# Two macaron transformer layers on one core: x's first tiles as four transfers, 48 identity turns ahead, GpSimd's first split behind the tokens; in the block attention a token rest and a value tile moved

## The chip, the core and the metric

The kernel runs on one core of a Trainium2 chip. The core has TensorE (PE; its weight loads are listed as PEld), VectorE (DVE), ScalarE (ACT), GpSimd (POOL) and SyncE (SP), which only issues transfers here. They run side by side and wait for each other through semaphores. The metric is device time in microseconds of one execution, the median of three runs. The profile comes from one further execution; its clock starts at the core's first instruction.

## What is computed

2048 tokens of width 512 (8 sequences of 256) go through six blocks, each with a layer normalisation ahead and a residual behind:

```
x = x + 0.5 * _L0_ffn_ref(_layernorm(x, axis=-1), ...)
x = x + _L0_attn_ref(_layernorm(x, axis=-1), ...)
x = x + 0.5 * _L0_ffn_ref(_layernorm(x, axis=-1), ...)
x = x + 0.5 * _L1_ffn_ref(_layernorm(x, axis=-1), ...)
x = x + _L1_attn_ref(_layernorm(x, axis=-1), ...)
x = x + 0.5 * _L1_ffn_ref(_layernorm(x, axis=-1), ...)
```

L0's feed-forward: `silu((x @ Wg.T) * ag) * ((x @ Wu.T) * au) @ Wd.T * ad`, with 1376 hidden units. L0's attention, the block attention of this document: a convolution over three tokens gives q, k and v of width 128; in blocks of 128 tokens 16 heads of 64 attend causally; then two projections. L1 is a feed-forward with low-rank additions and an attention over blocks of 64 tokens; neither is touched.

## The kernel before

**Numbers in two parts.** Each float32 operand is split into a high part in the form that TensorE multiplies fast and a rest (`_hi`, `_lo`). A product is three matmuls: hi x hi, lo x hi, hi x lo. GpSimd splits weights, ScalarE writes the high parts of activations, VectorE their rests.

**Feed-forward.** x stays in SBUF as 16 tiles of 128 x 512 and is worked on in four groups of four tiles. The 1376 hidden units are eleven blocks `m` of 128 (the last 96). A block is 24 matmuls for gate and up (`ffn_gate_up`, L227) and 12 for down (`down`, L244), the down part two blocks behind. Before a group, VectorE makes statistics (`bn_stats`, L322), aggregates (L329), GpSimd computes rstd (L162, L164), VectorE normalises into `xn`, a buffer of two tiles (L340), TensorE turns the tiles (L212), ScalarE copies the turned tiles as high parts (L287), VectorE writes rests (L348).

**Weights of a pass.** SP loads tiles gate, up, down of block 0, then of block 1 and so on into two stage buffers (`ffn_load`, L155), each load waiting until the split before last is done (`w_split`). GpSimd splits each tile in two instructions (`ffn_pool`, L188 and L190). TensorE's block `m` waits for its gate and up to be split.

**Opening.** SP issues x's group 0 as one transfer, identity, mask, parity, four scale loads and `ad`, then the weight tiles. ScalarE issues the other three groups of x once the first up tile has landed. VectorE waits for all constants, x's first group and all scales, halves `ad` (L405), and then does group 0. GpSimd splits the first gate tile right behind rstd.

**Block attention.** `attn0_loop` runs steps `(i, c)`, `c` = 0 to 3, for sequence `i`; each engine has its own `step` with an order written by hand, the engines stay in step by semaphores. A step holds work of several sequences: query and key products for three units ahead, scores two ahead, turned probabilities of this unit, weighing of the last one. Step 0 has two of the next sequence's three convolutions (36 matmuls each), step 1 the third; steps 2 and 3 turn the token tiles of the sequence after that. On PE, `step` in step 0 calls scores, `convolve(i + 1, 0)`, `weigh`, `values`, `convolve(i + 1, 1)`, `join`. Convolutions, token tiles and `project` share PSUM bank 7, queries, keys and values share bank 5, so each waits until the one before has been read. On DVE, step 2 has residual, sums and reciprocals of one unit (L1004, L1006), mask of another (`masked`, L991), the rest of the token tile (`token_rests`, L978), maxima (L998). Probabilities go scores (PE), mask and maxima (DVE), shift (POOL, L616), exponential (ACT, L912), sums and reciprocal (DVE), normalise (POOL, L621), turn (PE, L778). Up to sequence 2 the steps also carry merges of L1's low-rank weights (`merges`, PE L1719 and L1722, DVE L1734).

**End.** SP stores each group of x, 1 MB, when its four residuals are done (L1834).

## Time and profile before

| | us |
|---|---|
| median of 3 runs (2324.9 to 2327.5) | 2325.54 |
| the profiled execution | 2326.58 |
| its span | 2324.6 |
| PE busy | 2244.0 (97%) |
| DVE, ACT, POOL busy | 1016.7, 717.0, 768.2 |
| chain that ended last | PE 86%, DVE 7%, issue 3%, ACT 2%, POOL 1% |

The span runs from the first to the last instruction on the core; the execution is 2.0 longer than it. Matmuls overlap, so their durations add up to more than the time between their starts, and PE's share says little; the chain and the waits tell where the end is set. The block attention lies between about 395 and 785 us of the span. The mean granted TensorE clock is 0.993 of full speed.

### The profile page before, as it was taken

Reading aid. Unit: us, or ns where it says so; the run is one execution under the profiler, and the core shown is the slowest. Engines: PE = TensorE matmul, PEld = TensorE weight load, DVE = VectorE, ACT = ScalarE, POOL = GpSimd, SP = SyncE. Lnnn points to the kernel's source line nnn. Section 1 sums busy time; section 2 is a strip of 40 time slices with the busy share of each in tenths; the row PEclk is TensorE's granted clock in tenths of the full one; section 3 lists DMA queues with packets and bytes.
Section 4 is the critical chain, followed back from the end, with each engine's and each line's share of the span. In section 5 each row is a group of like instructions: output and inputs, shape, how many; then the busy total and the mean of one; then the engine's idle time right before and its main releaser. Section 6 shows DMA issues by size and latency. Waiting matters only on the chain.

```text
span 2324.6 us, 35994 instructions
## 1 busy us (share of the span) xinstructions
PE 2244.0 (97%) x13942; PEld 1857.7 (80%) x13942; DVE 1016.7 (44%) x2530; ACT 717.0 (31%) x1548; POOL 768.2 (33%) x670
## 2 busy tenths in 40 slices
PE   6999999999999899999999999989999998999999
PEld 5888887887888688888888888878878786888887
DVE  2233243565656523323322223377777775232221
ACT  1112111344445312211111111156666663112111
POOL 5500042233434760002710002357666667600000
PEclk9999999999999999999999999999999999999999
DMA  5200022421000230001300000100000002200000
GB/s 162 74 0 0 0 55 75 137 73 49 1 0 1 60 88 1 1 0 28 99 25 0 0 0 23 50 2 2 2 3 2 2 2 61 77 19 18 0 19 18
DMA packets 39717, 71.24 MB, mean 31 GB/s; under 512 B 5248, under 2 KB 7040, under 8 KB 39584
## 3 DMA queue, kind: packets, MB, share of 16 engines
q1 hardware_dynamic: 38000, 66.28, 9.6%
q10 hardware_dynamic: 1584, 3.15, 0.4%
q8 instruction: 89, 1.46, 0.3%
q14 instruction: 44, 0.36, 0.1%
HBM read 56.76 MB, written 12.65 MB: 30 GB/s over the span
## 4 chain that ended last, share of the span: by engine, by line
PE 86%; DVE 7%; issue 3%; ACT 2%; POOL 1%; DMA 0%; DVEq 0%; SPq 0%; POOLq 0%; ACTq 0%
PE ps L227 41%; PE ps L244 20%; PE ps L687 7%; PE ps L1290 4%; PE ps L1328 3%; PE ps L1313 2%; PE ps L1299 2%; PE ps L1344 2%; PE ps L212 1%; DVE sb_a_p L1548 1%; PE ps L1361 1%; PE ps L1722 1%; DVE sb_a_sums L1004 1%; PE ps L765 1%; POOL sb_a_p L621 1%
## 5 line engine op out<-in xcount | busy, mean ns | idle before, releaser
L227 PE MATMUL ps<-sb_ffn_xT_hi,sb_ffn_gate_hi 128*128 128x512 f32 (+1 forms) x704 | 275.6, 392 | 2.8 <-DVE sb_ffn_xT_lo L348 2.8
L244 PE MATMUL ps<-sb_ffn_down_hi,sb_ffn_hT_hi 128*128 128x512 f32 (+1 forms) x704 | 276.6, 393 | 0.0
L227 PE MATMUL ps<-sb_ffn_xT_lo,sb_ffn_gate_hi 128*128 128x512 f32 (+1 forms) x704 | 275.0, 391 | 0.0
L227 PE MATMUL ps<-sb_ffn_xT_hi,sb_ffn_gate_lo 128*128 128x512 f32 (+1 forms) x704 | 274.8, 390 | 0.0
L244 PE MATMUL ps<-sb_ffn_down_hi,sb_ffn_hT_lo 128*128 128x512 f32 (+1 forms) x704 | 274.3, 390 | 0.0
L227 PE MATMUL ps<-sb_ffn_xT_hi,sb_ffn_up_lo 128*128 128x512 f32 (+1 forms) x704 | 274.2, 389 | 0.0
L227 PE MATMUL ps<-sb_ffn_xT_lo,sb_ffn_up_hi 128*128 128x512 f32 (+1 forms) x704 | 274.2, 389 | 0.0
L244 PE MATMUL ps<-sb_ffn_down_lo,sb_ffn_hT_hi 128*128 128x512 f32 (+1 forms) x704 | 274.1, 389 | 0.0
L227 PE MATMUL ps<-sb_ffn_xT_hi,sb_ffn_up_hi 128*128 128x512 f32 (+1 forms) x704 | 274.0, 389 | 0.0
L302 ACT ACTIVATE sb_ffn_hT_hi<-sb_ffn_act 128x512 fp32r<-128x512 f32 (+1 forms) x176 | 111.2, 632 | 523.1 <-DVE sb_ffn_act L361 523.1
L361 DVE SCALAR_TENSOR_TENSOR sb_ffn_act<-ps,sb_ffn_act 128x512 f32<-128x512 f32 (+1 forms) x88 | 60.8, 691 | 430.8 <-PE ps L227 430.8
L361 DVE SCALAR_TENSOR_TENSOR sb_ffn_act<-ps,sb_ffn_au,sb_ffn_act 128x512 f32<-128x512 f32 (+1 forms) x88 | 66.0, 750 | 392.8 <-PE ps L227 391.3
L162 POOL TENSOR_SCALAR sb_ffn_var_eps<-sb_ffn_mv 128x4 f32<-128x4 f32 x16 | 3.2, 197 | 690.1 <-DVE sb_ffn_mv L329 689.7
L364 DVE TENSOR_TENSOR sb_ffn_hT_lo<-sb_ffn_act,sb_ffn_hT_hi 128x512 fp32r<-128x512 f32 (+1 forms) x176 | 136.1, 773 | 122.8 <-ACT sb_ffn_hT_hi L302 122.8
L1240 POOL TENSOR_TENSOR sb_a_p<-sb_a_p,sb_a_recip 128x512 f32<-128x512 f32 (+1 forms) x128 | 185.2, 1468 | 2.7 <-DVE sb_a_recip L1563 2.6
L227 PEld LDWEIGHTS ps<-sb_ffn_xT_hi,sb_ffn_gate_hi 128*128 128x128 f32 (+1 forms) x704 | 130.8, 186 | 33.3 <-DVE sb_ffn_xT_lo L348 3.4
L227 PEld LDWEIGHTS ps<-sb_ffn_xT_hi,sb_ffn_gate_lo 128*128 128x128 f32 (+1 forms) x704 | 130.9, 186 | 30.0
L244 PEld LDWEIGHTS ps<-sb_ffn_down_hi,sb_ffn_hT_lo 128*128 128x128 f32 (+1 forms) x704 | 132.1, 188 | 27.9
L227 PEld LDWEIGHTS ps<-sb_ffn_xT_lo,sb_ffn_gate_hi 128*128 128x128 f32 (+1 forms) x704 | 131.0, 186 | 29.2
L227 PEld LDWEIGHTS ps<-sb_ffn_xT_hi,sb_ffn_up_lo 128*128 128x128 f32 (+1 forms) x704 | 130.4, 185 | 29.5
L227 PEld LDWEIGHTS ps<-sb_ffn_xT_lo,sb_ffn_up_hi 128*128 128x128 f32 (+1 forms) x704 | 130.4, 185 | 29.4
L244 PEld LDWEIGHTS ps<-sb_ffn_down_hi,sb_ffn_hT_hi 128*128 128x128 f32 (+1 forms) x704 | 132.2, 188 | 27.2
(174 smaller groups left out, 4535.8 us busy)
## 6 DMA issues: line engine op xcount, KB each, us to landing
sb_ffn_stage<-in_L_gate SPq DMA_DIRECT2D x20, 256.0 KB, 2.7
sb_ffn_stage<-in_L_up SPq DMA_DIRECT2D x20, 256.0 KB, 2.7
sb_ffn_stage<-in_L_down SPq DMA_DIRECT2D x20, 256.0 KB, 2.6
sb_ffn_stage<-merged_gate SPq DMA_DIRECT2D x20, 256.0 KB, 2.7
sb_ffn_stage<-merged_up SPq DMA_DIRECT2D x20, 256.0 KB, 2.7
sb_ffn_stage<-merged_down SPq DMA_DIRECT2D x20, 256.0 KB, 2.6
sb_a_stage<-in_a_w SPq DMA_DIRECT2D x18, 256.0 KB, 2.7
out<-sb_x SPq DMA_DIRECT2D x4, 1024.0 KB, 4.3
```

The costliest lines, as they stand in the source:

```text
L227: last = pe.matmul(ps[0:width(m), 2 * (m % 2) + i, :], w[a][:, c:c + width(m)], M.xT[b][:, k, :], start=(k == 0 and q == 0), stop=(k == KD ...
L244: last = pe.matmul(ps[:, 4 + t, :], M.hT[a][0:width(m), m % HR, t * P:(t + 1) * P], M.down[b][0:width(m), m, :], start=(m == 0 and q == 0) ...
L302: act.activation(M.hT[0][0:r, m % HR, :], M.act[0:r, m % 2, :], ACT.Copy).then_inc(s.h_hi, 1)
L361: dve.scalar_tensor_tensor(out=a, in0=ps[0:r, 2 * (m % 2) + 1, :], scalar=scale, in1=a, op0=ALU.mult, op1=ALU.mult).then_inc(s.h, 1)
L364: dve.tensor_tensor(M.hT[1][0:r, m % HR, :], a, f32(M.hT[0][0:r, m % HR, :]), ALU.subtract).then_inc(s.h_lo, 1)
L687: last = pe.matmul(out, left(a), right(b), start=(j == 0 and q == 0), stop=(j == n - 1 and q == 2))
L1240: pool.tensor_tensor(rows_of(n, u), rows_of(n, u), per_head(M.recip, u, n), ALU.mult).then_inc(s.p, 1)
L1290: last = pe.matmul(ps[:, 7, n * SEQ:(n + 1) * SEQ], M.w[w][k][a][:, t * P:(t + 1) * P], M.xT[b][:, k, :], start=(k == 0 and q == 0), stop= ...
L1299: last = pe.matmul(ps[:, 7, t * SEQ:(t + 1) * SEQ], M.xT[a][:, k, t * P:(t + 1) * P], M.w["wv"][k][b][:, h * SEQ:(h + 1) * SEQ], start=(k ...
L1313: last = pe.matmul(ps[:, j, qt * P:(2 * qt + 1) * P], M.q[rows, t % 2, e, qt * P:(qt + 1) * P], M.k[rows, t % 2, 0:(qt + 1) * P], start=Tr ...
L1328: last = pe.transpose(ps[:, 4 + (3 * u + n) % 2, j * P:(j + 1) * P], M.p[:, u % PBUFS, j, n * P:(n + 1) * P], C.ident[:, :])
L1344: last = pe.matmul(ps[2 * HD1 * j:2 * HD1 * (j + 1), 6, kt * P:SEQ], M.vx[:, kt, UH * t + j, 2 * HD1 * e:2 * HD1 * (e + 1)], pT[:, u % 2, ...
```

## The change

- **Opening.** x's group 0 becomes four transfers, each with its own semaphore; VectorE takes each tile's statistics as it lands. Identity and scales are issued by ScalarE; mask, parity and `ad` go behind the second group of x. The engines wait only for what they use next; `ad` is halved behind the tokens. Normalising is one `scalar_tensor_tensor` per tile instead of `tensor_scalar`, into four buffers: `xn` and the still unused `act`. TensorE turns the identity 48 times as soon as it is there, into a PSUM bank that nobody reads. GpSimd waits for all four normalised tiles before its first split.
- **Block attention, PE and ACT, step 0.** `values(n, 1, 0)` stands behind `convolve(i + 1, 1)`, and its copy on ScalarE behind that of the convolution.
- **Block attention, DVE, step 2.** `token_rests(i + 2, 0)` stands ahead of `masked`.
- **End.** The last group leaves as four transfers, one behind each residual.

```diff
-def ffn_scales(sp, s, M, A):
+def ffn_scales(act, s, M, A):
 
     full = NM - 1
     for dst, n in ((M.ag, "ag"), (M.au, "au")):
-        sp.dma_start(dst[:, 0:full], A[n]).then_inc(s.scale_in, 16)
-        sp.dma_start(dst[0:width(full), full:NM], A[f"{n}_tail"]).then_inc(s.scale_in, 16)
-    sp.dma_start(M.ad[:, :], A["ad"].partition_broadcast(P)).then_inc(s.scale_in, 16)
+        act.dma_start(dst[:, 0:full], A[n]).then_inc(s.scale_in, 16)
+        act.dma_start(dst[0:width(full), full:NM], A[f"{n}_tail"]).then_inc(s.scale_in, 16)
...
         if n == first and not opened:
             rstd(n * NG)
+            pool.wait_ge(s.xn, GT)
         for m in range(NM):
...
+def ffn_opening_xn(M, t):
+
+    return (M.xn if t < 2 else M.act)[:, t % 2, :]
+
+
+def ffn_opening_tensor(pe, s, M, C, ps):
+
+    for t in range(12):
+        for k in range(KD):
+            pe.transpose(ps[:, 4, k * P:(k + 1) * P], C.ident[:, :], C.ident[:, :])
+    for half in range(2):
+        pe.wait_ge(s.xn, 2 * half + 2)
+        for t in (2 * half, 2 * half + 1):
+            for k in range(KD):
+                last = pe.transpose(ps[:, t, k * P:(k + 1) * P], ffn_opening_xn(M, t)[:, k * P:(k + 1) * P], C.ident[:, :])
+        last.then_inc(s.t_done, 1)
+
+
+def ffn_opening_vector(dve, s, M, X, x_tile_in, ps):
+
+    for t in range(GT):
+        dve.wait_ge(x_tile_in[t], 16)
+        last = dve.bn_stats(M.bn[:, t, :], X(0, t))
+    last.then_inc(s.bn, 1)
+    dve.wait_ge(s.bn, 1)
+    ffn_aggregate(dve, s, M)
+    dve.wait_ge(s.rstd, 1)
+    for t in range(GT):
+        dve.scalar_tensor_tensor(out=ffn_opening_xn(M, t), in0=X(0, t), scalar=M.mv[:, t, 0:1],
+                                 in1=M.rstd[:, t:t + 1].to_broadcast([P, D]), op0=ALU.subtract, op1=ALU.mult)\
+            .then_inc(s.xn, 1)
+    ffn_token_rests(dve, s, M, ps, 0, 0, 0)
+    ffn_token_rests(dve, s, M, ps, 0, 1, 2)
...
     if not opened:
-        ffn_transposes(pe, s, M, C, ps, first * NG, 0, 0)
-        ffn_transposes(pe, s, M, C, ps, first * NG, 1, 2)
+        ffn_opening_tensor(pe, s, M, C, ps)
...
     if not opened:
-        act.wait_ge(s.scale_in, 80)
         ffn_token_parts(act, s, M, ps, first * NG, 0, 0)
         ffn_token_parts(act, s, M, ps, first * NG, 1, 2)
+        act.wait_ge(s.scale_in, 64)
...
-                    for arrived in x_in[1:]:
+                    for arrived in x_in:
...
     if not opened:
-        dve.wait_ge(s.scale_in, 80)
+        ffn_opening_vector(dve, s, M, X, x_tile_in, ps)
+        dve.wait_ge(s.scale_in, 64)
+        dve.wait_ge(s.ad_in, 16)
         dve.tensor_scalar(M.ad[:, :], M.ad[:, :], 0.5, None, ALU.mult).then_inc(s.ad_halved, 1)
         dve.wait_ge(s.ad_halved, 1)
         dve.sem_inc(s.acc_free, GT)
-        ffn_statistics(dve, s, M, X, 0)
-        dve.wait_ge(s.bn, 1)
-        ffn_aggregate(dve, s, M)
-        ffn_normalise(dve, s, M, X, 0, 0, 0)
-        ffn_normalise(dve, s, M, X, 0, 0, 1)
-        ffn_token_rests(dve, s, M, ps, 0, 0, 0)
-        ffn_token_rests(dve, s, M, ps, 0, 1, 2)
...
             weigh(n, u)
         n = i + c // 2
-        if exists(n):
+        if exists(n) and c:
             values(n, int(c < 2), c % 2)
         if c < 2 and exists(i + 1):
             convolve(i + 1, c + 1)
+        if exists(n) and c == 0:
+            values(n, 1, 0)
...
             outputs(n, u)
         n = i + c // 2
-        if exists(n):
+        if exists(n) and c:
             values(n, int(c < 2), c % 2)
         if c < 2 and exists(i + 1):
             convolved(i + 1, c + 1)
+        if exists(n) and c == 0:
+            values(n, 1, 0)
...
             reciprocals(n, u)
-        n, u = unit_of(i, c + 2)
-        if exists(n):
-            masked(n, u)
         if c == 2 and exists(i + 2) and not first_tokens(i + 2):
             token_rests(i + 2, 0)
+        n, u = unit_of(i, c + 2)
+        if exists(n):
+            masked(n, u)
         if c == 3 and exists(i + 2) and not first_tokens(i + 2):
...
-            x_load(sp, 0)
-            for dst, n in ((C.ident, "ident"), (C.mask, "mask"), (C.parity, "parity")):
-                sp.dma_start(dst[:, :], A[n]).then_inc(const_in, 16)
+            for t in range(GT):
+                sp.dma_start(x[:, t, :], A["x"][t * P:(t + 1) * P, :]).then_inc(x_tile_in[t], 16)
             for n, (p, s, chain_) in enumerate(run):
-                if chain_ and n == 0:
-                    ffn_scales(sp, s, M_ffn, A)
...
-            for g in range(NG):
-                if chain_:
-                    done = NG * (chain_.first + len(chain_.layers) - 1) + g + 1
-                    sp.wait_ge(s.acc_free, GT + GT * done)
-                else:
-                    over(sp, len(run))
+            for g in range(NG - 1):
+                done = NG * (chain_.first + len(chain_.layers) - 1) + g + 1
+                sp.wait_ge(s.acc_free, GT + GT * done)
                 sp.dma_start(out[g * GROUP:(g + 1) * GROUP, :].rearrange("(t p) d -> p t d", p=P),
                              x[:, g * GT:(g + 1) * GT, :]).then_inc(x_out, 16)
-            sp.wait_ge(x_out, 16 * NG)
+            for t in range(NT - GT, NT):
+                sp.wait_ge(s.acc_free, GT + NT * (chain_.first + len(chain_.layers) - 1) + t + 1)
+                sp.dma_start(out[t * P:(t + 1) * P, :], x[:, t, :]).then_inc(x_out, 16)
+            sp.wait_ge(x_out, 16 * (NG - 1 + GT))
...
-            pool.wait_ge(const_in, 48)
             for n, (p, s, chain_) in enumerate(run):
+                if n:
+                    pool.wait_ge(const_in, 32)
...
-            pe.wait_ge(const_in, 48)
+            pe.wait_ge(ident_in, 16)
...
+            act.dma_start(C.ident[:, :], A["ident"]).then_inc(ident_in, 16)
+            ffn_scales(act, s_ffn, M_ffn, A)
             act.wait_ge(s_ffn.stage_in[1], 16)
-            for g in range(1, NG):
+            x_load(act, 1)
+            act.dma_start(M_ffn.ad[:, :], A["ad"].partition_broadcast(P)).then_inc(s_ffn.ad_in, 16)
+            for dst, n in ((C.mask, "mask"), (C.parity, "parity")):
+                act.dma_start(dst[:, :], A[n]).then_inc(const_in, 16)
+            for g in range(2, NG):
...
-            dve.wait_ge(const_in, 48)
-            dve.wait_ge(x_in[0], 16)
             for n, (p, s, chain_) in enumerate(run):
+                if n:
+                    dve.wait_ge(const_in, 32)
```

Where the order is written by hand in several functions, these rows show what each engine now does in what order. First the opening on VectorE, before (`sb_ffn_ad` is the output scale, `bn` and `mv` are statistics, `xn` normalised tiles, `xT_lo` turned rests):

```order
L405 TENSOR_SCALAR sb_ffn_ad<-sb_ffn_ad 128x512
L322 BN_STATS sb_ffn_bn<-sb_x 128x6 x4
L329 BN_AGGR sb_ffn_mv<-sb_ffn_bn 128x2 x4
L340 TENSOR_SCALAR sb_ffn_xn<-sb_x,sb_ffn_mv,sb_ffn_rstd 128x512 x4
L348 TENSOR_TENSOR sb_ffn_xT_lo<-ps,sb_ffn_xT_hi 128x2x4x128 x2
```

and after:

```order
L229 BN_STATS sb_ffn_bn<-sb_x 128x6 x4
L363 BN_AGGR sb_ffn_mv<-sb_ffn_bn 128x2 x4
L235 SCALAR_TENSOR_TENSOR sb_ffn_xn<-sb_x,sb_ffn_mv,sb_ffn_rstd 128x512 x2
L235 SCALAR_TENSOR_TENSOR sb_ffn_act<-sb_x,sb_ffn_mv,sb_ffn_rstd 128x512 x2
L382 TENSOR_TENSOR sb_ffn_xT_lo<-ps,sb_ffn_xT_hi 128x2x4x128 x2
L441 TENSOR_SCALAR sb_ffn_ad<-sb_ffn_ad 128x512
```

The halving of `ad` moved from the first place to the last, and the normalisations write to two tensors.

Step 2 of sequence 0 on VectorE; later ones also have a residual behind `pT` (`xn` normalised tokens, `pT` turned probabilities, `sums` and `recip` their sums and reciprocals, `p` probabilities, `mx` maxima), before:

```order
L972 TENSOR_SCALAR sb_a_xn<-sb_x,sb_attn_mv,sb_attn_rstd 128x512 x2
L1012 TENSOR_SCALAR sb_a_pT<-ps 128x512
L1004 TENSOR_REDUCE sb_a_sums<-sb_a_p 128x8
L1006 RECIPROCAL sb_a_recip<-sb_a_sums 128x8
L991 TENSOR_TENSOR sb_a_p<-ps,sb_mask 128x1024
L978 TENSOR_TENSOR sb_a_xT_lo<-ps,sb_a_xT_hi 128x4x128
L998 TENSOR_REDUCE sb_a_mx<-sb_a_p 128x8
```

and after:

```order
L1005 TENSOR_SCALAR sb_a_xn<-sb_x,sb_attn_mv,sb_attn_rstd 128x512 x2
L1045 TENSOR_SCALAR sb_a_pT<-ps 128x512
L1037 TENSOR_REDUCE sb_a_sums<-sb_a_p 128x8
L1039 RECIPROCAL sb_a_recip<-sb_a_sums 128x8
L1011 TENSOR_TENSOR sb_a_xT_lo<-ps,sb_a_xT_hi 128x4x128
L1024 TENSOR_TENSOR sb_a_p<-ps,sb_mask 128x1024
L1031 TENSOR_REDUCE sb_a_mx<-sb_a_p 128x8
```

The token rest and the mask changed places; all else stands.

Step 0 of sequence 1 on ScalarE (`cv_hi` the convolution, `oT_hi` weighed values, `v` the value tile, `q` and `k` queries and keys), before:

```order
L912 ACTIVATE sb_a_p<-sb_a_p 128x1024
L889 ACTIVATE sb_a_cv_hi<-ps,sb_a_bias 128x256
L889 ACTIVATE sb_a_oT_hi<-ps,sb_a_bias 128x256 x2
L907 ACTIVATE sb_a_v<-ps 128x512
L889 ACTIVATE sb_a_cv_hi<-ps,sb_a_bias 128x256
L889 ACTIVATE sb_a_q<-ps,sb_a_bias 128x256
L889 ACTIVATE sb_a_k<-ps,sb_a_bias 128x256
```

and after:

```order
L943 ACTIVATE sb_a_p<-sb_a_p 128x1024
L920 ACTIVATE sb_a_cv_hi<-ps,sb_a_bias 128x256
L920 ACTIVATE sb_a_oT_hi<-ps,sb_a_bias 128x256 x2
L920 ACTIVATE sb_a_cv_hi<-ps,sb_a_bias 128x256
L938 ACTIVATE sb_a_v<-ps 128x512
L920 ACTIVATE sb_a_q<-ps,sb_a_bias 128x256
L920 ACTIVATE sb_a_k<-ps,sb_a_bias 128x256
```

The copy of the value tile went behind that of the second convolution, directly ahead of the next queries; on TensorE the products stand in the same way.

## Rows read from the trace of the kernel before

**Rows 1.** Chain of waits, 0 to 60 us: start, length, what.
```profile
1.22 0.49 SPq L1813
...
4.61 4.45 DMA sb_ffn_ad<-in_ad
...
9.78 2.48 DVE sb_ffn_bn L322 x4
...
14.20 2.25 DVE sb_ffn_xn L340 x2
...
16.59 1.95 PE ps L212 x8
...
23.97 18.23 PE ps L227 x72
...
44.92 5.44 PE ps L227 x24
```

**Rows 2.** Timeline, opening, GpSimd: start, length, instruction, count, idle before and releaser.
```profile
14.14 0.62 POOL L188 TENSOR_SCALAR sb_ffn_gate_hi<-sb_ffn_stage 128x512 fp32r<-128x512 f32 x1
...
22.29 0.62 POOL L188 TENSOR_SCALAR sb_ffn_down_hi<-sb_ffn_stage 128x512 fp32r<-128x512 f32 x1 [4.01 <-DMA sb_ffn_stage<-in_L_down]
...
34.80 1.29 POOL L190 TENSOR_TENSOR sb_ffn_up_lo<-sb_ffn_stage,sb_ffn_up_hi 128x512 fp32r<-128x512 f32 x1
```

**Rows 3.** Transfers, 0 to 24 us: count, size, us from issue to landing.
```profile
sb_x<-in_x SPq DMA_DIRECT2D x1, 1024.0 KB, 5.3
...
sb_ffn_stage<-in_L_down SPq DMA_DIRECT2D x1, 256.0 KB, 6.0
...
sb_ident<-in_ident SPq DMA_DIRECT2D x1, 64.0 KB, 5.0
```

**Rows 4.** Transfers, 0 to 60 us.
```profile
sb_ffn_stage<-in_L_gate SPq DMA_DIRECT2D x7, 256.0 KB, 2.6
```

**Rows 5.** Waits of TensorE, 380 to 860 us: idle in total, times, longest.
```profile
PE ps L687 <- DVE sb_a_xT_lo L978: 4.8, 5, 1.2
...
PE ps L687 <- DVE sb_a_cv_lo L966: 1.8, 4, 0.5
```

**Rows 6.** Timeline, one step 2 of the block attention.
```profile
615.22 0.60 ACT L893 ACTIVATE sb_a_xT_hi<-ps 128x512 fp32r<-128x512 f32 x1 [0.60 <-PE ps L719]
...
616.48 1.23 DVE L991 TENSOR_TENSOR sb_a_p<-ps,sb_mask 128x1024 f32<-128x1024 f32 x1 [0.36 <-issue]
...
617.62 0.68 DVE L978 TENSOR_TENSOR sb_a_xT_lo<-ps,sb_a_xT_hi 128x512 fp32r<-128x512 f32 x1
...
618.36 0.50 PE L687 MATMUL ps<-sb_a_w_hi,sb_a_att_hi 128*128 128x512 f32 x1 [1.25 <-DVE sb_a_xT_lo L978]
```

**Rows 7.** Timeline, a merge that waits for a residual.
```profile
525.18 0.69 PE L1719 MATMUL ps<-sb_merge_narrow,sb_merge_wide 16*128 16x512 f32 x1 [0.83 <-DVE sb_x L1026]
```

**Rows 8.** Timeline, step 2 ahead of the first sequence.
```profile
422.34 1.22 DVE L991 TENSOR_TENSOR sb_a_p<-ps,sb_mask 128x1024 f32<-128x1024 f32 x1 [1.16 <-PE ps L765]
...
422.91 0.60 ACT L893 ACTIVATE sb_a_xT_hi<-ps 128x512 fp32r<-128x512 f32 x1 [0.84 <-PE ps L719]
```

**Rows 9.** Timeline, one step 0 and the query product behind it.
```profile
635.86 0.48 DVE L966 SCALAR_TENSOR_TENSOR sb_a_cv_lo<-ps,sb_a_bias,sb_a_cv_hi 128x256 fp32r<-128x256 f32 x1
...
636.27 0.50 PE L687 MATMUL ps<-sb_a_w_hi,sb_a_cv_hi 128*128 128x512 f32 x1
...
642.66 0.38 PE L687 MATMUL ps<-sb_a_cv_hi,sb_a_w_hi 128*128 128x256 f32 x1 [0.47 <-DVE sb_a_cv_lo L966]
```

**Rows 10.** Timeline, step 3: value product, and the next query product.
```profile
625.28 0.50 PE L687 MATMUL ps<-sb_a_w_hi,sb_a_cv_hi 128*128 128x512 f32 x1
...
626.93 0.38 PE L687 MATMUL ps<-sb_a_cv_hi,sb_a_w_hi 128*128 128x256 f32 x1
```

**Rows 11.** Timeline, the last residuals.
```profile
2317.13 2.74 DVE L378 SCALAR_TENSOR_TENSOR sb_x<-ps,sb_x 128x512 f32<-128x512 f32 x4 [4.00 <-PE ps L244]
```

**Rows 12.** Transfers, 2300 to 2325 us.
```profile
out<-sb_x SPq DMA_DIRECT2D x1, 1024.0 KB, 4.3
```

More of the change, by code:

```diff
@@ L101, in ffn_sems @@
     (s.w_hi, s.w_split, s.bn, s.stats, s.var_eps, s.rstd, s.xn, s.t_done, s.x_hi, s.x_lo, s.gate_done, s.up_done,
-     s.silu, s.h, s.h_hi, s.h_lo, s.down_done, s.acc_done, s.acc_scaled, s.acc_free, s.scale_in, s.ad_halved) = (
+     s.silu, s.h, s.h_hi, s.h_lo, s.down_done, s.acc_done, s.acc_scaled, s.acc_free, s.scale_in, s.ad_in, s.ad_halved) = (
         sem(f"{tag}_{n}") for n in (
@@ L105, in ffn_sems @@
             "up_done", "silu", "h", "h_hi", "h_lo", "down_done", "acc_done", "acc_scaled", "acc_free", "scale_in",
-            "ad_halved"))
+            "ad_in", "ad_halved"))
     return s
@@ L364, in ffn_hidden, with ffn_vector @@
     dve.tensor_tensor(M.hT[1][0:r, m % HR, :], a, f32(M.hT[0][0:r, m % HR, :]), ALU.subtract).then_inc(s.h_lo, 1)
-def ffn_vector(dve, s, M, X, x_in, ps, first, layers, opened, tokens):
+def ffn_vector(dve, s, M, X, x_tile_in, x_in, ps, first, layers, opened, tokens):
     def residual(g, xg, w):
@@ L1042, in step @@
             reciprocals(n, u)
+        if c == 2 and exists(i + 2) and not first_tokens(i + 2):
+            token_rests(i + 2, 0)
         n, u = unit_of(i, c + 2)
@@ L1045, in step @@
             masked(n, u)
-        if c == 2 and exists(i + 2) and not first_tokens(i + 2):
-            token_rests(i + 2, 0)
         if c == 3 and exists(i + 2) and not first_tokens(i + 2):
@@ L1758, in program @@
         L1 = Layer(merged["gate"], merged["up"], merged["down"], scaled=False)
-        const_in, consts, x_out = (sem(n) for n in ("const_in", "consts", "x_out"))
-        x_in = [sem(f"x_in{g}") for g in range(NG)]
+        ident_in, const_in, consts, x_out = (sem(n) for n in ("ident_in", "const_in", "consts", "x_out"))
+        x_tile_in = [sem(f"x_tile_in{t}") for t in range(GT)]
+        x_in = [sem(f"x_in{g}") for g in range(1, NG)]
         kinds = {"f0": [L0], "f01": [L0, L1], "f1": [L1]}
@@ L1806, in x_load @@
             engine.dma_start(x[:, g * GT:(g + 1) * GT, :],
[L1807 removed]
+                             A["x"][g * GROUP:(g + 1) * GROUP, :].rearrange("(t p) d -> p t d", p=P))\
+                .then_inc(x_in[g - 1], 16)
         @block.sync
         def _(sp):
[L1811 to L1813 removed]
+            for t in range(GT):
+                sp.dma_start(x[:, t, :], A["x"][t * P:(t + 1) * P, :]).then_inc(x_tile_in[t], 16)
             for n, (p, s, chain_) in enumerate(run):
[L1815 to L1816 removed]
                 if chain_ and L1 in chain_.layers:
@@ L1905, in _ @@
                             int(run[n + 1][0] == "a0"))
-                    ffn_vector(dve, s, M_ffn, X, x_in, ps, chain_.first, chain_.layers, opened(n), tokens)
+                    ffn_vector(dve, s, M_ffn, X, x_tile_in, x_in, ps, chain_.first, chain_.layers, opened(n), tokens)
                     continue
```

1 line of the change is left out of this document (removed).

## The prediction

> **What bounds the kernel now.** I read the chain of waits first, for the opening; then the waits by engine for the block attention; then the timeline around each wait; then the transfers. TensorE carries nearly the whole chain, so an edit pays only where TensorE stands idle and nothing else is late behind the thing removed. Three such places are touched.
>
> The opening: in the chain the first ends with the transfer of `ad`, 4.45 us after its issue at 4.61, so VectorE begins only behind 9.1, although x was there earlier: its issue stands 0.49 ahead of the 1.22 of the identity, and 5.3 later, at 6.0, it has landed [rows 1, 3]. Four statistics take 2.48; 1.94 later (end 12.26 to 14.20: aggregation and rstd) the first two token tiles are normalised, in 2.25, because GpSimd's weight split runs beside them from 14.14 [rows 1, 2]. The tiles then go round through two buffers, and the first product starts at 23.97. 72 matmuls take 18.23 there; at the 5.44 per 24 of the row after they would take 16.32, so 1.9 is a TensorE at its lower clock [rows 1]. GpSimd meanwhile waits 4.01 for the first down tile, whose transfer took 6.0 where its fellows take 2.6: the other three quarters of x are loading [rows 2 to 4].
>
> The block attention: TensorE waits 4.8 us in five places for VectorE's token rest, 1.8 in four for a convolution rest [rows 5]. The end: one transfer of 1024 KB behind the last residual, 4.3 us to land [rows 11, 12].
>
> **Opening, term by term.** *Tokens.* The wait for `ad` goes; so do the waits for mask and parity, and the four scale loads leave SP's queue for ScalarE's, where nothing is due before the first turn. x's same megabyte is queued first, as four. Its last tile lands between 4.7 (a fourth issue at about 2.1, plus the 2.6 of a lone 256 KB) and 6.5 (the 6.0 of now, plus half a microsecond for later issues) [rows 1, 3, 4]; I take 5.8, near the upper end, since the bytes are the same. One statistic of 0.62 is left behind it: 6.4. The unchanged 1.94 gives 8.4. Four normalisations follow, now `scalar_tensor_tensor`: between 0.62 each (a statistic, which reads the same tile) and 1.12 (beside GpSimd) [rows 1]; I take 0.7, as GpSimd is held off: 11.2. No buffer has to come free, two tiles going into `act`.
>
> *GpSimd.* Its first split is held until all four are done, so it starts at 11.2 against 14.14: gain 2.9, although without the hold it could start at 8.4. That is the price of the hold, 2.8, on what I take for the bound. Two instructions, 0.62 and 1.29, make a split [rows 2]: the first ends at 13.2 and releases the down tile's transfer. The rest of x is issued once the first `up` tile is in, some four microseconds earlier than now, so the collision is further along: between the 2.6 of a free queue and the 6.0 of now [rows 3, 4], I take 4.5. It lands at 17.7. From that point, now 22.29, to the end of the third `up` split, 34.80 + 1.29 = 36.09, six splits take 13.8 [rows 2]: 31.5. The third block starts then, and its 24 + 12 matmuls (5.44 and half of it, 2.72) bring the fourth block at 39.7 against 44.92 [rows 1]. **Gain 5.2**; with the low ends 8.6, with the high ends 3.0.
>
> *TensorE.* Eight turns take 1.95 at the lower clock [rows 1], so 48 end between 6 and 12 us after the identity, wherever the clock rises; 9 to 14. Late ones would delay the first token turns by up to 3, which the weights hide, as follows. Tokens are split by about 15.5 when the turns are in time. Started there at the higher clock, TensorE alone could have its fourth block at 15.5 + 3 x 5.44 + 2.72 = 34.5, but the weights are not there. So the 1.9 of clock is mostly hidden behind GpSimd.
>
> **Block attention.** *Token rest before mask*, VectorE, step 2 of each sequence. The rows of one [rows 6]: ScalarE has the token's high part at 615.82; VectorE begins the mask at 616.48, the rest at 617.62, and `project` on TensorE starts at 618.36 after 1.25 idle. In the new order the rest needs no wait, since its input is 0.66 early; mask and maxima then end where they ended, because it is the same work in a row. GpSimd's shift follows the maxima, so nothing behind is later. The 4.8 goes, except in the sequence where a weight merge then waits for the residual (525.18, 0.83 idle) [rows 7]: VectorE's work up to there is unchanged, so 0.8 stays: 4.0. One earlier wait, before a merge in sequence 0, may give 0.4. In the step before the first sequence the order turns against it: the mask starts at 422.34, while the high part is ready only at 423.51 [rows 8]; VectorE now stands for 1.2 with two merges behind the mask that TensorE needs. Cost 0 to 1.2; I take 1.2, since that stretch is full of such merges.
>
> *Value tile behind the convolution*, step 0, seven sequences. Now TensorE runs convolution 0, weigh, value (636.27), convolution 1, join, and then waits 0.47 idle for the rest of convolution 1 (642.66) [rows 9]. With the value product behind convolution 1 this wait is covered. Two new ones come. Convolution 1 needs the rest of convolution 0, which ends at 636.34, 0.07 after TensorE is free: 0.1 to 0.3. And the next query product needs the value's bank: at step 3, where a join alone stands between them, value to query is 1.65 [rows 10]. From weigh's end to the query: now 6.39 [rows 9]; then 0.2 for the wait, 4.3 for the convolution and 1.6: 6.1. So 0.3 for each of six sequences, 1.9 together; in sequence 0 a merge already fills the gap and the product is simply added, 0.7. Net 1.2; bounds 0 and 2.5.
>
> **Gain 4.0 + 0.4 - 1.2 + 1.2 = 4.4**, bounds 1.5 and 8.
>
> **The end.** Three tiles leave while VectorE still adds; the last, 256 KB, is issued where the megabyte was. No store of that size stands in these rows; as a load it takes 2.6 against 4.3 [rows 4, 12]. **Gain 1.7**, bounds 1.2 (the tiles ahead of it still moving) and 2.3.
>
> The rule that speaks against both splits is in the Trainium skill, page "DMA: Bandwidth & Descriptors", section "Bandwidth": batch transfers to at least 1 MiB, because (section "Anatomy of one DMA") each pays about 2.0 us whatever its size. By that fit, an estimate, a tile is 2.6 and four in a row 10.4. The trace agrees on the 2.6 for one; that four would pay it one after the other, the second transfer of this kernel speaks against [rows 1, 3].
>
> **The sum** is against the profiled execution: 2326.58 us, of which the span is 2324.6; the median shown is 2325.54, 1.0 below. 5.2 + 4.4 + 1.7 = 11.3. 2326.6 - 11.3 = 2315.3; set on the median, **2314.2**.
>
> **Rivals.**
> - *The turning gives all.* If the held splits are not the bound (the down tile lands early, splits go faster than six in 13.8), the opening yields up to 44.92 - 34.5 = 10.4, and the total is 16.5: 2309.0. Against it: two stage buffers, each refilled only behind a split. Chance 0.13.
> - *Attention is a ring, not TensorE.* Scores, mask, maxima, shift, exponential, sums, reciprocal, normalise, turn go round through four engines. If that ring sets the pace of a sequence, the freed waits reappear at the next turn and only the 1.2 lost before the first sequence stays: 5.2 + 1.7 - 1.2 = 5.7, 2319.8. For it: VectorE's work around the token rest is dense [rows 6]. Against it: the waits listed are for rests, which lie outside the ring [rows 5]. Chance 0.14.
> - *Each transfer pays in a row.* Four tiles on SP's queue at 2.6 each [rows 4] land at 11.1 instead of 5.8; tokens are done at 16.5, the `up` tile behind them is as late, and the down tile then meets all of x's rest: first split done 18.5, + 6.0 + 13.8 = 38.3, 2.2 after now. At the end, four times 2.6 from the first residual tile (2317.13 and a quarter of 2.74) is 2328.2, 4.0 after now [rows 11, 12]. With 4.4 gained between: 1.8 slower, 2327.3. It decides once tiles land more than about 2.4 apart. The identity, next in the queue behind x, lands at 1.22 + 5.0 = 6.2, only 0.2 after it [rows 1, 3]. Chance 0.03.
> - *The clock.* Two waits of one to two microseconds in the opening, on a TensorE just raised, can lower it again, and shifted waits can do so in the attention; one such stretch costs about the 1.9 above. One or two more: 2316 to 2318. Chance 0.12.
>
> **How the numbers follow.** The forecast has 0.58 (2310 to 2318). The gainful ends together (8.6 + 6 + 2.3) give 2308.6, the dear ones (3.0 + 1.5 + 1.2) 2319.8. The range **2307.5 to 2320** takes in these and most of the first two rivals. About 0.2% (4.7 us) can be told from no change: faster by more, below 2320.9: 0.58 + 0.13 + 0.12 + 0.11 of the ring = **0.94**; within, 0.03 of the ring and 0.02 of the row of transfers: **0.05**; slower **0.01**.
>
> **What would show it.** Right: last x tile before 6.5, GpSimd's first split at about 11, the third block starting at the end of the third `up` split near 31; no idle time before `project` 1 that ends on a token rest; a short wait for the value's bank after join; last store about 2.5 after its issue. Wrong: the third block much before 29 or after 34; a lower clock in the first 40 us after the turning; turns waiting for GpSimd in mid-stage; tiles landing 2 us apart.

## The result: 2323.03 us, less than half of what was forecast

| | before | after |
|---|---|---|
| median, us (12 runs each) | 2328.35 (2324.9 to 2331.85) | 2323.03 (2316.72 to 2328.45) |
| ratio, 95% interval | | 0.9979 [0.9969, 0.9988] |
| span of the profiled execution | 2324.6 | 2319.6 |
| mean granted clock in it | 0.993 | 0.989 |

On the median of 2325.54 the ratio gives 2320.7 (2318.3 to 2322.7). The forecast was 2314.2, and the range ended at 2320. The changed kernel also spreads more: its two fastest runs (clock 0.992 and 0.993) took 2316.7 and 2317.2, its two slowest (0.986 and 0.987) 2327.6 and 2328.5.

Where the 5.0 us of span come from, between four places found in both traces (first convolution, first gate and up block behind the block attention, start of the last residuals, end of the span):

| stretch | before | after | gain | forecast |
|---|---|---|---|---|
| start to first convolution | 395.59 | 393.67 | 1.9 | 5.2 |
| block attention | 391.12 | 391.51 | -0.4 | 4.4 |
| from there to the last residuals | 1530.42 | 1529.18 | 1.2 | 0 |
| last residuals to the end | 7.47 | 5.24 | 2.2 | 1.7 |

The third row is no work of the change: the kernel before has a stretch of lower clock at 1529 us, which this execution lacks.

**The opening.** The chain of waits of after, start, length, what; it answers to [rows 1]:

```profile
2.10 4.50 DMA sb_x<-in_x
...
9.24 1.42 DVE sb_ffn_xn L235 x2
10.66 1.33 DVE sb_ffn_act L235 x2
...
12.07 0.64 POOL sb_ffn_gate_hi L187
...
27.38 13.25 PE ps L262 x48
...
43.35 5.44 PE ps L262 x24
```

The fourth block starts at 43.35 against 44.92. The last x tile landed at 6.60, the tokens were normalised by 12.0, and GpSimd's first split began at 12.07 against 14.14. Of these two microseconds 1.3 are left at the end of the third `up` split. The timeline of GpSimd and TensorE in after, answering to [rows 2]:

```profile
20.37 0.62 POOL L187 TENSOR_SCALAR sb_ffn_down_hi<-sb_ffn_stage 128x512 fp32r<-128x512 f32 x1 [4.39 <-DMA sb_ffn_stage<-in_L_down]
...
27.38 0.79 PE L262 MATMUL ps<-sb_ffn_xT_hi,sb_ffn_gate_hi 128*128 128x512 f32 x1 [5.51 <-POOL sb_ffn_up_lo L189]
...
33.50 1.29 POOL L189 TENSOR_TENSOR sb_ffn_up_lo<-sb_ffn_stage,sb_ffn_up_hi 128x512 fp32r<-128x512 f32 x1
34.93 0.47 PE L262 MATMUL ps<-sb_ffn_xT_hi,sb_ffn_gate_hi 128*128 128x512 f32 x1
```

GpSimd waits 4.39 for the first down tile (4.01 before), since that tile again takes 6.2 us beside the rest of x. TensorE stands 5.51 ahead of the second block, and in that wait its clock falls. This is the window in which it is low (columns as in the next tables):

```profile
24.80:31.60 6.80, 4.22 (x10) 0.50 0.31 88
```

It reaches the third block at 34.93, 0.14 behind the third `up` split, without a wait there. At the 5.44 of a block at the higher clock it would have been there at 32.8 and would have waited. So GpSimd sets this stretch, as forecast, but later than forecast and by little: in r2_after (below) the lower clock lasts longer, and TensorE is the last.

```profile
395.59:440.25 44.66, 42.72 (x314) 0.89 0.44 145
440.25:488.62 48.37, 46.80 (x388) 1.00 0.34 109
488.62:541.04 52.42, 49.25 (x406) 1.00 0.22 67
541.04:587.48 46.44, 44.72 (x387) 1.00 0.09 29
587.48:716.97 129.49, 124.04 (x1100) 1.00 0.00 1
716.97:786.71 69.74, 60.51 (x538) 0.98 0.03 8
```

and after:

```profile
393.67:441.26 47.59, 44.17 (x314) 0.86 0.46 154
441.26:491.67 50.41, 48.23 (x389) 0.97 0.28 88
491.67:546.23 54.56, 52.06 (x407) 0.94 0.22 65
546.23:591.26 45.03, 44.39 (x386) 1.00 0.10 29
591.26:715.66 124.40, 123.46 (x1100) 1.00 0.00 1
715.66:785.18 69.52, 60.45 (x539) 0.98 0.03 8
```

From sequence 2 on the change wins 1.41 + 5.09 + 0.22 = 6.7 us. In the three rows above, those with weight merges, it loses 2.93 + 2.04 + 2.14 = 7.1, at a lower mean clock in each. TensorE's waits there, answering to [rows 5]:

```profile
PE ps L1752 <- DVE sb_x L1059: 2.0, 1, 2.0
PE ps L716 <- DVE sb_merge_slot L1767: 1.7, 2, 0.9
PE ps L1755 <- DVE sb_merge_slot L1767: 1.7, 1, 1.7
PE ps L1755 <- DVE sb_a_xT_lo L1011: 0.8, 1, 0.8
```

The five waits of `project` for a token rest are gone. In their place stand one of 2.0 for a residual ahead of a merge (0.83 in [rows 7], with 0.76 for the rest just ahead of it), one of 1.7 for a merge (0.45 before), and a new one of 0.85 ahead of a convolution.

**The end**, answering to [rows 11, 12], timeline and transfers:

```profile
2314.36 2.74 DVE L412 SCALAR_TENSOR_TENSOR sb_x<-ps,sb_x 128x512 f32<-128x512 f32 x4 [4.00 <-PE ps L279]
...
2315.07 2.38 SPq L1867 DMA_DIRECT2D out<-sb_x  x4
```

```profile
out<-sb_x SPq DMA_DIRECT2D x4, 256.0 KB, 2.1
```

A store of one tile lands 2.1 after its issue, against 4.3 for the megabyte.

### The profile page after: what moved, and what is told of

Read it like the earlier page. It is cut to its first block, busy times and chain, and to the rows that moved or that the text cites. A ratio compares the mean times of both kernels' runs of the same rounds, so it can differ in the third digit from the quotient of the medians.

```text
span 2319.6 us, 36096 instructions
## 1 busy us (share of the span) xinstructions
PE 2253.0 (97%) x13990; PEld 1868.7 (81%) x13990; DVE 1019.2 (44%) x2530; ACT 716.9 (31%) x1548; POOL 767.6 (33%) x670
## 4 chain that ended last, share of the span: by engine, by line
PE 87%; DVE 6%; issue 3%; ACT 2%; POOL 1%; DMA 0%; DVEq 0%; SPq 0%; POOLq 0%; ACTq 0%
PE ps L262 41%; PE ps L279 20%; PE ps L716 7%; PE ps L1323 4%; PE ps L1361 3%; PE ps L1346 2%; PE ps L1332 2%; PE ps L1377 2%; PE ps L247 1%; DVE sb_a_p L1581 1%; PE ps L1394 1%; PE ps L794 1%; PE ps L1755 1%; POOL sb_a_p L650 1%; DVE sb_a_sums L1037 1%
## 5 line engine op out<-in xcount | busy, mean ns | idle before, releaser
L262 PEld LDWEIGHTS ps<-sb_ffn_xT_hi,sb_ffn_up_hi 128*128 128x128 f32 (+1 forms) x704 | 130.5, 185 | 29.3
```

The source lines that it names most:

```text
L262: last = pe.matmul(ps[0:width(m), 2 * (m % 2) + i, :], w[a][:, c:c + width(m)], M.xT[b][:, k, :], start=(k == 0 and q == 0), stop=(k == KD ...
```

## Experiments

Ratios are to the kernel before, with 95% intervals; fourth block is the start of that block in the chain of waits (44.92 before, 43.35 after).

**e1_opening.** The change with both edits of the attention and that of the end taken back.

```diff
-        if exists(n) and c:
+        if exists(n):
             values(n, int(c < 2), c % 2)
...
-        if exists(n) and c == 0:
-            values(n, 1, 0)
...
-            for t in range(NT - GT, NT):
-                sp.wait_ge(s.acc_free, GT + NT * (chain_.first + len(chain_.layers) - 1) + t + 1)
-                sp.dma_start(out[t * P:(t + 1) * P, :], x[:, t, :]).then_inc(x_out, 16)
```

> The change's opening alone; attention and end as before. Theory 1 (GpSimd's splits set the opening, the held first split and the slow down tile cost more than forecast; the lower clock behind the 5.5 us gap is hidden): fourth block of the first group near 43.2 us against 44.92, total 1.5 to 2 us under the kernel before, the rest of the program unchanged. Theory 2 (the opening upsets the clock later on): fourth block as in theory 1, but the block attention, whose code is the old one, loses time too, total at or above the kernel before. Forecast on record: 5.2 us under.

Median 2327.94, ratio 1.0003 [0.9993, 1.0013]. Fourth block at 43.71; the third `up` split ended 0.15 ahead of the third block; first convolution at 394.01, 1.6 earlier than before. In the profiled execution the attention, with its old code, then took 394.86 against 391.12, with a stretch of lower clock at 483.7 to 490.5 us that the profile of before lacks. So the opening's gain is 1.2 to 1.6 at its own end and cannot be told from nothing in the total, whose interval reaches 1.6 us below no change. TensorE waited 1.53 for the third `up` split here. That the opening itself calls for the later stretch is not shown.

**e2_rest.** The kernel before, with the token rest moved.

```diff
+        if c == 2 and exists(i + 2) and not first_tokens(i + 2):
+            token_rests(i + 2, 0)
         n, u = unit_of(i, c + 2)
         if exists(n):
             masked(n, u)
-        if c == 2 and exists(i + 2) and not first_tokens(i + 2):
-            token_rests(i + 2, 0)
```

> The kernel before with the token rest ahead of the mask, nothing else. Theory 1 (the edit wins in the sequences without merges and gives it back in those with merges): the waits for the token rest go; each of the last four sequences is 1.0 to 1.25 us shorter, some 4 us in all; the step before the first sequence and the first two sequences lose 2 to 5 us, by a longer wait for merges (1.7 against 0.45) and added lower-clock stretches right behind; total within 2 us of the kernel before. Theory 2 (lower-clock stretches fall anywhere, whatever the edit): late sequences shorter as above, early ones with no more lower clock than before: 3 to 4 us under. Forecast on record: 3.2 under.

Ratio 0.9989 [0.9980, 0.9998], median 2324.84. The windows by sequence:

```profile
395.17:441.70 46.53, 42.76 (x314) 0.89 0.42 139
441.70:489.87 48.17, 46.83 (x388) 1.00 0.33 109
489.87:542.39 52.52, 48.95 (x407) 1.00 0.22 68
542.39:587.75 45.36, 44.40 (x386) 1.00 0.09 30
587.75:713.17 125.42, 123.25 (x1100) 1.00 0.00 1
```

At the clock of before, row by row: +1.87, -0.20, +0.10, -1.08, -4.07; the attention is 3.4 shorter, as the forecast's 3.2 for this edit. But its parts differ: 5.2 won where no merges are left, and 1.9, not 1.2, lost ahead of sequence 0. No more lower clock than before came with it, as the second theory has it. In sequence 1 nothing is won: the wait for the rest, 0.76, only moves into the wait for the residual:

```profile
526.51 0.69 PE L1719 MATMUL ps<-sb_merge_narrow,sb_merge_wide 16*128 16x512 f32 x1 [2.00 <-DVE sb_x L1026]
```

**e3_value.** The kernel before, with the value tile moved (the same lines on ScalarE).

```diff
-        if exists(n):
+        if exists(n) and c:
             values(n, int(c < 2), c % 2)
         if c < 2 and exists(i + 1):
             convolve(i + 1, c + 1)
+        if exists(n) and c == 0:
+            values(n, 1, 0)
```

> The kernel before with the value tile behind the convolution, nothing else. Theory 1: each of the last four sequences is 0.4 to 0.6 us shorter (some 2 us), while in sequence 0, where merges stand around the value product, the convolution waits 0.85 for a merge that the product covered, and one lower-clock stretch may follow: total 0 to 2 us under. Theory 2 (clock falls anywhere): 2 us under. Forecast on record: 1.2 under.

Ratio 1.0009 [0.9999, 1.0018], median 2330.11: no gain, rather a loss. From sequence 2 on it wins the 0.3 a sequence of the forecast (46.12 against 46.44; 128.47 against 129.49 for three), less than the 0.4 to 0.6 expected here. Sequence 0 took 51.19 against 48.37, with the 0.85 wait ahead of the convolution and a lower clock behind it (0.96 for the row). The row ahead of it took 47.82 against 44.66 although nothing is changed there; this is a difference between executions.

**e4_late.** The changed kernel, with the moves of the attention only where no merges are left.

```diff
+        late = not isinstance(i, int) or i >= 2
-        if c == 2 and exists(i + 2) and not first_tokens(i + 2):
+        if late and c == 2 and exists(i + 2) and not first_tokens(i + 2):
             token_rests(i + 2, 0)
         n, u = unit_of(i, c + 2)
         if exists(n):
             masked(n, u)
+        if not late and c == 2 and exists(i + 2) and not first_tokens(i + 2):
+            token_rests(i + 2, 0)
...
-        if exists(n) and c:
+        if exists(n) and not (c == 0 and (not isinstance(i, int) or i >= 3)):
...
-        if exists(n) and c == 0:
+        if exists(n) and c == 0 and (not isinstance(i, int) or i >= 3):
```

> The changed kernel, but in the block attention the token rest stands ahead of the mask only from sequence 2 on and the value tile behind the convolution only from sequence 3 on, where no merges are left; the steps with merges keep the old order. Theory 1: the last four sequences keep their 6.7 us, the first three lose nothing any more (first convolution of sequence 3 some 1.5 to 2 us earlier than before instead of 3.8 later), the extra lower-clock stretches between 434 and 537 us are gone: 5 to 7 us under the changed kernel, 2316 to 2318. Theory 2 (the lower-clock stretches don't hang on the order there): same as the changed kernel, 2322 to 2324, lower-clock stretches still there or elsewhere.

Ratio 0.9962 [0.9948, 0.9975], median 2318.67, and the windows are those of before in the early rows and those of after in the late ones:

```profile
393.99:438.70 44.71, 42.72 (x315) 0.89 0.43 145
438.70:487.09 48.39, 46.82 (x388) 1.00 0.34 109
487.09:539.50 52.41, 49.24 (x407) 1.00 0.22 68
539.50:584.87 45.37, 44.42 (x386) 1.00 0.09 29
584.87:709.27 124.40, 123.43 (x1101) 1.00 0.00 1
```

In this execution the 7.1 us of the early sequences are gone with the moves there, and with them the waits of 1.7, 0.85 and 2.0. The median lies 4.4 under that of the changed kernel, where 5 to 7 were expected; the two intervals just overlap.

**g1_value1.** The changed kernel with the value tile put back in sequence 0 alone.

```diff
-        if exists(n) and c:
+        if exists(n) and not (c == 0 and (not isinstance(i, int) or i >= 1)):
...
-        if exists(n) and c == 0:
+        if exists(n) and c == 0 and (not isinstance(i, int) or i >= 1):
```

> The changed kernel with one step put back: in sequence 0 alone the value tile stands ahead of the convolution again. Theory 1 (the moved value product no longer fills the wait for a merge ahead of that convolution, 0.85 us, and a lower clock follows there more often): 2 to 3.5 us under the changed kernel, near 2320, the 0.85 gone; what is left against e4_late, some 1.5 us, is the token rest in the early sequences. Rival (the value tile is not what the early sequences lose by): as the changed kernel, 2323.

Ratio 0.9954 [0.9941, 0.9968], median 2319.9; the 0.85 is gone and sequence 0 takes 48.31, against 50.41, 50.47 and 48.89 in the three executions of the changed kernel. There the one moved product costs 0.6 to 2.2 us, where the edit wins 0.3 a sequence later on. The total does not show it: r1_after and r2_after, the changed kernel in the same series, took 2321.58 and 2317.07, one on either side, and the whole attention took 391.03 here, as the row ahead of sequence 0 ran at a clock of 0.81. The total is also not to be told from e4_late's, so what the early token rests cost in the total (1.9 + 0.1 - 0.2 by the trace of e2_rest) stays below what these runs resolve.

**r1_after, r2_after.** The changed kernel twice more.

> The changed kernel once more, for a second look at where its lower-clock stretches fall. If they hang on the waits that the change makes, they are again at 427 to 451 and at 530 to 537 us. If such a wait only lets one come, some are absent and others at new places, while the waits themselves (1.7 for a merge, 0.85 ahead of the convolution, 2.0 for a residual) are the same to 0.1 us; the time follows the count, about half of each stretch's length.

> The changed kernel a third time, as r1_after: same waits to 0.1 us in all three; the lower-clock stretches at the same places if they hang on these waits alone, at varying places if a wait only lets one come.

2321.58 and 2317.07. The waits repeat: 1.70, 0.85 and 1.98 to 2.00 in all three executions. The clock behind them does not. Sequence 0 in r2_after, 1.5 shorter than in after:

```profile
442.19:491.08 48.89, 46.70 (x388) 1.00 0.33 107
491.08:545.54 54.46, 51.98 (x406) 0.94 0.21 66
```

The 36 matmuls of the convolution behind the 0.85 took 6.06 at 447.69 in after, 6.07 in r1_after and 4.53 in r2_after: one stretch of lower clock there costs 1.5. The whole attention took 391.51, 392.05 and 388.89.

The opening differs too. In r2_after the second block ran at the lower clock until about 34.4:

```profile
28.51 0.80 PE L262 MATMUL ps<-sb_ffn_xT_hi,sb_ffn_gate_hi 128*128 128x512 f32 x1 [4.13 <-POOL sb_ffn_up_lo L189]
...
36.95 0.39 PE L262 MATMUL ps<-sb_ffn_xT_hi,sb_ffn_gate_hi 128*128 128x512 f32 x1
```

TensorE came to the third block at 36.95, 1.8 behind the end of the third `up` split (35.13). The fourth block started at 45.28 and the first convolution at 395.57, so nothing of the opening's gain was left. The old opening reached the first convolution at 395.17 to 396.20 (before, e2_rest, e3_value), the new one otherwise at 393.67 to 394.35 (after, r1_after, e1_opening, e4_late, g1_value1).

**f1_nohold.** From here on e4_late is the base. GpSimd's first split no longer waits for the tokens.

```diff
             rstd(n * NG)
-            pool.wait_ge(s.xn, GT)
```

> The kernel of e4_late, in which GpSimd starts its first split without waiting for the four normalised tiles. Theory 1 (GpSimd's chain sets the opening, and the hold is its first term): first split at about 9.3 us (end of rstd) against 12.1 to 12.8, the four normalisations slower beside it (between 0.71 and 1.12 each, tokens up to 1.6 later), third up split ends 2 to 3 us earlier, near 32, fourth block near 40.7 against 43.2, total 2 to 3 under e4_late. Rival (TensorE, its lower clock and its tokens, sets the opening): fourth block at or behind 43.2, total the same or 1 to 2 over. Forecast on record: the hold costs 2.8 on the bound.

Ratio 0.9942 [0.9921, 0.9963], median 2314.03. The chain:

```profile
9.46 2.78 DVE sb_ffn_xn L234 x2
12.25 2.71 DVE sb_ffn_act L234 x2
...
18.46 13.59 PE ps L261 x48
...
32.14 0.76 DVE sb_ffn_act L394
...
41.39 5.44 PE ps L261 x24
```

First split at 9.41, third `up` split done at 32.80, fourth block 41.39 against 43.34 in e4_late: 1.95 earlier. The hold does protect the normalisations (1.39 each without it, 0.70 with it), but the fourth block comes earlier without it.

**f2_xlate.** The other three groups of x issued behind the third block.

```diff
             act.activation(M.hT[0][0:r, m % HR, :], M.act[0:r, m % 2, :], ACT.Copy).then_inc(s.h_hi, 1)
+            if late and isinstance(g, int) and g == 0 and m == 2:
+                late()
...
-            x_load(act, 1)
...
-            for g in range(2, NG):
-                x_load(act, g)
```

> The kernel of e4_late, in which ScalarE issues the other three groups of x behind the third block of the first group (near 34 us) instead of behind the first up tile (8 us). Theory 1 (GpSimd's chain, and in it the first down tile, which takes 6.2 us beside x against 2.6 alone): down tile lands near 16.7 against 20.3, third up split ends near 31 against 34.8, fourth block at 39 to 40 against 43.2, total 3 to 4 under e4_late unless the late x slows later tiles or the statistics of the second group (near 52 us). Rival (TensorE's clock sets the opening): same as e4_late.

Ratio 0.9943 [0.9930, 0.9957], median 2315.46. The down tile now takes 2.6:

```profile
17.15 0.62 POOL L187 TENSOR_SCALAR sb_ffn_down_hi<-sb_ffn_stage 128x512 fp32r<-128x512 f32 x1 [0.78 <-DMA sb_ffn_stage<-in_L_down]
...
49.88 0.47 PE L262 MATMUL ps<-sb_ffn_xT_hi,sb_ffn_gate_hi 128*128 128x512 f32 x1 [1.98 <-POOL sb_ffn_up_lo L189]
```

The third `up` split ended at 31.14 against 34.77, and the fourth block started at 39.58 against 43.18 in the timeline: the collision of the down tile with x had cost the opening 3.6. Part of it is handed on, since the fifth block now waits 1.98 for a split whose tile came beside the late x.

**f3_filler.** 64 more identity turns between the first and second block.

```diff
             ffn_gate_up(pe, s, M, ps, g, n, m)
+            if filler and m == 0 and isinstance(g, int) and g == 0:
+                for k in range(64):
+                    pe.transpose(ps[:, 4, (k % KD) * P:(k % KD + 1) * P], C.ident[:, :], C.ident[:, :])
```

> The kernel of e4_late with 64 more turns of the identity, into the same unread bank, between the first and the second block of the first group, where TensorE otherwise stands 3 to 5.5 us. Theory 1 (GpSimd's chain): the lower clock around 24 to 32 us may go, but the third block still starts at the end of the third up split near 34.8 and the fourth near 43; total as e4_late within 1 us. Rival (the lower clock behind that gap sets the opening): second block 2 us faster and fourth block 1.5 to 2 us earlier, total 1.5 to 2 under e4_late.

Ratio 0.9960 [0.9942, 0.9978]. The turns took 6.99, from 23.91 to 30.90, which is 3.2 beyond the point where e4_late starts its second block (27.72); the fourth block came at 44.52, 1.2 later. Too many turns, so this run says nothing on the clock; the next one does.

**f4_noturn.** No identity turns ahead of the tokens.

```diff
-    for t in range(12):
-        for k in range(KD):
-            pe.transpose(ps[:, 4, k * P:(k + 1) * P], C.ident[:, :], C.ident[:, :])
```

> The kernel of e4_late without the 48 turns of the identity ahead of the tokens. Theory 1 (GpSimd's chain): TensorE is at the lower clock for its first 10 us or so, the first two blocks take 5 to 8 us longer in all, which the gap ahead of the second block swallows for the most part; fourth block 43 to 45, total 0 to 2 over e4_late. Rival (the raised clock carries the opening's gain): fourth block 3 us later, total 3 over.

Ratio 0.9948 [0.9933, 0.9963]; fourth block at 43.62 against 43.34. TensorE's first block takes 8.2 us of work (17.48 to 28.00, of which 2.29 are waiting) against the 5.44 of a later one, and it does not matter: it still waits 2.29 and 1.45 for the second and third `up` split. In e4_late, with the turns, the first block took as long (16.81 to 27.72, of which 2.61 are waiting): the clock had fallen again from about 15.6 on, while TensorE waited 3.00 for weights. In this order the 48 turns are worth nothing that can be measured.

**g2_spread.** f1_nohold, with x's other groups issued one behind each of the blocks 1 to 3.

```diff
+            if late and isinstance(g, int) and g == 0 and 1 <= m < NG:
+                late(m)
```

> The kernel of f1_nohold (no hold of GpSimd's first split), with the other three groups of x issued by ScalarE one behind each of the blocks 1, 2 and 3 of the first group. Theory 1 (GpSimd's chain sets the opening, the hold and the collision with x are its two avoidable terms): down tile lands near 14 us, third up split ends near 28.5 to 30, fourth block 37 to 39 against 41.2 of f1_nohold and 39.6 of f2_xlate, without the 2 us gap that f2_xlate has behind the fourth block; total 2310 to 2313. Rival (TensorE becomes the bound, its tokens and lower clock): fourth block not before 40, total as f1_nohold, 2314.

Ratio 0.9928 [0.9913, 0.9943], median 2313.91 (before in the same series 2330.24): the lowest ratio of all, but the median is that of f1_nohold. GpSimd did what was expected, the third `up` split ending at 29.91, but the fourth block came at 41.75 and not at 37 to 39:

```profile
15.65 1.98 PE ps L220 x8
...
19.99 19.04 PE ps L261 x72
...
41.75 5.44 PE ps L261 x24
```

```profile
15.00:25.20 10.20, 7.18 (x20) 0.50 0.39 104
```

The rival won this one: TensorE is the bound. Its tokens come late (normalised beside GpSimd), and its clock falls at 15.0 for 10.2 us, while it waits for them; 72 matmuls take 19.04.

## Why the prediction was wrong, step by step

**Right.** That GpSimd's chain sets the opening and TensorE's clock is hidden behind it, in five of the six executions with this opening. In after, e1_opening, e4_late, g1_value1 and r1_after the third block starts 0.14 to 0.20 behind the end of the third `up` split; in r2_after it starts 1.8 behind it, and there the clock was the bound. The "lower clock in the first 40 us" that the prediction names as a sign of being wrong came in all six. rstd, the price of a normalisation (0.70), the end of the identity turns (11.2). The sign and size of the attention edits where no merges are: 0.3 for a value tile (measured 0.32 to 0.34), 4.0 for four token rests (5.2, by 1.08 to 1.36 each). So the ring of the second rival does not set a sequence's pace. The end: 2.2 within 1.2 to 2.3. Four transfers did not pay in a row: the last x tile landed at 6.60 (7.31 in e1_opening, 7.49 in g2_spread), half a microsecond to one and a half behind the megabyte. By the fit of the Trainium skill (page "DMA: Bandwidth & Descriptors", section "Anatomy of one DMA", made for transfers issued from GpSimd), taken four times in a row, it would have been 10.4 behind its issue, an estimate; no run here comes near it.

**Wrong, the opening: 1.6 instead of 5.2 at the fourth block** (1.6 again in r1_after, 0.4 later than before in r2_after). The step that failed is "I take 4.5" for the down tile. Up to the end of the third `up` split, forecast at 31.5 and measured at 34.79, the 3.3 are: the first split 0.9 late (x's last tile 0.8 later than taken), the down tile 1.8 slower (6.3 from the end of the split that releases it to its own split), six splits 0.6 slower (14.4). The dear end of the bounds, 6.0, was the right one: the rest of x was issued earlier, as I had reckoned, but its megabytes took 8.0 (median) from issue to landing, and they were still moving when the down tile was issued at 14.07. f2_xlate shows the size of that collision by taking it away: 3.6. The hold, which the prediction priced at 2.8 without asking whether it pays, costs 2.0 by f1_nohold. The stated high end, 3.0, was too kind: it takes in 6.5 for the tile and 6.0 for the down tile, but not the dear normalisation of 1.12, with which it would have been 1.3. The normalisations kept to 0.70, so the miss lies elsewhere: the down tile passed its high end by 0.3, and the six splits had no bounds.

**Wrong, the block attention: -0.4 instead of 4.4** (-0.9 in r1_after, 2.2 in r2_after). The step that failed is the sum itself: it takes each new or longer wait at its own length and puts the lower clock at nothing, leaving it to the fourth rival. Where the clock stays as before, the terms come out. e2_rest gives 3.4 against 3.2, though by two misses that cancel: 5.2 won late instead of 4.0, and 1.9 lost ahead of sequence 0 instead of 1.2. e3_value gives 1.2 against 1.2 from sequence 0 on, an estimate that takes the lower clock of its row (0.96 of 51.19 us) off. Two places where the clock fell had their waits priced about right.

- "0.8 stays", where a merge waits for the residual. VectorE's order up to the residual is only permuted, so the residual comes when it came, and TensorE, 0.76 early, waits for it in one piece of 2.0. In e2_rest the row is only 0.10 longer. With the lower clock behind that wait it is 2.0 to 2.1 longer (54.46 to 54.56 in the changed kernel against 52.42).
- "In sequence 0 a merge already fills the gap and the product is simply added, 0.7." What the forecast did not see is that the product had filled the wait for a merge in front of the convolution: the convolution starts where it did, 6.43 behind the start of its row, after 0.85 of waiting, and the product follows. At the higher clock that is 0.5 (r2_after). In three of four executions the clock fell behind the 0.85, and the row was 2.0 to 2.8 longer.

**The clock**, fourth rival, 0.12, came true in kind and was sized too small, as "one or two stretches". What the lower clock takes from the block attention, each row's length times what its granted clock lacks to 1.00, is 6.7 + 1.5 + 3.3 + 1.4 = 12.9 us in after and 4.9 + 1.4 = 6.3 before: 6.6 more, at most, since some of it falls into waits. The early sequences lost 7.1 where the forecast, summed over the same rows, was 1.2. So most of the miss is clock; the waits alone, at the clock of before, are 1.9 to 2.0 ahead of sequence 0 (e2_rest, r2_after) and 0.5 in sequence 0 (r2_after). Not all of that clock can be laid to the change. The row ahead of sequence 0 had 0.87 to 0.92 with its old order (before, e1_opening, e3_value, e4_late) and 0.81 to 0.89 with the new one (after, r1_after, r2_after, e2_rest, g1_value1), so its share in after, 1.8 us, lies within what executions differ by.

One slip in the forecast's range: its gainful end counts the attention with 6, where the bound stated for it was 8. The result lies beyond the other end, so nothing hangs on it.

## What to carry to other kernels

A move that frees an engine in a steady loop must be priced again in each unrolled step where something else is interleaved: there the moved piece may be what covers a wait. With the moves kept to the steady steps (e4_late) the attention took 6.3 us less than before in its one traced execution; with the moves everywhere it took 0.9 more to 2.2 less in three. A wait in front of a fixed later point (a residual, a merge) is not removed by arriving earlier; two short waits become one long one. Where a transfer in the chain meets a bulk load, moving both by the same amount gains nothing on the collision: delay or spread the bulk load, then look at once for the next bound.
